# Linear attention with all tiles alike, TensorE's loop over two tiles

**Trace summary.** How to read it: one execution, slowest core, us unless ns; L and a number is a source line. 1 busy time by engine, 2 the same in 40 slices (tenths; PEclk the granted TensorE clock), 3 DMA queues, 4 the chain that set the end, 5 groups by cost and what they waited for, 6 DMA issues and landing times. The chain is left out here.

```text
span 2803.2 us, 76695 instructions
## 1 busy us (share of the span) xinstructions
PE 2665.2 (95%) x28304; PEld 2206.7 (79%) x28304; DVE 1700.0 (61%) x3562; ACT 1377.5 (49%) x3699; POOL 1313.8 (47%) x1627
## 2 busy tenths in 40 slices
PE   8997999999999999998499999999999999999997
PEld 6875877787887787776378888888888888888885
DVE  4434555555555555554457777777777777777765
ACT  3332323333333333332276766676667766766672
POOL 3442211111111111111367777777777777777764
PEclk9998999999999999999699999999999999999998
DMA  4432111111111111110311111111111111011100
GB/s 148 134 94 83 62 47 50 53 50 47 47 47 47 47 53 52 47 47 28 101 38 49 49 47 46 48 48 59 48 34 48 59 48 48 34 59 48 48 24 31
DMA packets 78982, 154.22 MB, mean 55 GB/s; under 512 B 16656, under 2 KB 16656, under 8 KB 78256
## 3 DMA queue, kind: packets, MB, share of 16 engines
q1 hardware_dynamic: 78768, 150.98, 17.1%
HBM read 101.47 MB, written 49.48 MB: 54 GB/s over the span
## 5 line engine op out<-in xcount | busy, mean ns | idle before, releaser
L1247 ACT ACTIVATE stage<-b_heads,b_shift,b_q_inv 128x121 f32<-128x121 f32 x1024 | 450.8, 465 | 60.0 <-DVE b_shift L1427 60.0
L1128 POOL TENSOR_TENSOR stage<-stage,b_inv 128x484 f32<-128x484 f32 x256 | 263.5, 1039 | 276.8 <-DVE b_inv L1436 276.8
L355 POOL TENSOR_TENSOR a_kv_prev<-a_kv_sum,a_own_head 128x264 f32<-128x264 f32 x96 | 72.4, 774 | 620.5 <-DVE a_kv_sum L458 393.7
L1260 ACT ACTIVATE b_pt<-b_tr 121x512 f32<-121x512 f32 x256 | 139.5, 599 | 194.3 <-PE b_tr L1475 194.3
L189 PE MATMUL b_proj<-b_wq_hi,b_xt_hi 128*128 128x512 f32 x512 | 215.9, 422 | 12.5 <-DVE b_xt_lo L1410 12.5
L1247 ACT ACTIVATION_READ_ACCUMULATOR stage<-b_heads,b_shift,b_q_inv 128x1 f32 x1024 | 223.2, 218 | 0.0
L1146 POOL TENSOR_TENSOR b_q_inv<-b_q_sum,b_half 128x16 f32<-128x16 f32 x64 | 213.5, 3336 | 0.0
L189 PE MATMUL b_proj<-b_wo_hi,b_ot_hi 128*128 128x512 f32 x512 | 212.7, 415 | 0.0
L1422 DVE TENSOR_REDUCE b_top<-b_heads 128x4 f32<-128x484 f32 x256 | 168.6, 659 | 62.5 <-PE b_heads L1494 62.5
L189 PE MATMUL b_proj<-b_wq_lo,b_xt_hi 128*128 128x512 f32 x512 | 203.8, 398 | 0.0
L189 PE MATMUL b_proj<-b_wq_hi,b_xt_lo 128*128 128x512 f32 x512 | 203.1, 397 | 0.0
(11 more groups left out here) (194 smaller groups left out, 7599.6 us busy)
## 6 DMA issues: line engine op xcount, KB each, us to landing
a_x_in<-in_x SPq DMA_DIRECT2D x64, 256.0 KB, 2.7
a_x_res<-in_x SPq DMA_DIRECT2D x64, 256.0 KB, 2.6
x_scratch<-a_x_out SPq DMA_DIRECT2D x64, 256.0 KB, 2.0
b_x_in<-x_scratch SPq DMA_DIRECT2D x64, 256.0 KB, 2.7
b_x_res<-x_scratch SPq DMA_DIRECT2D x64, 256.0 KB, 2.9
out<-b_y_out SPq DMA_DIRECT2D x64, 256.0 KB, 2.0
keys_scratch<-c_kt SPq DMA_DIRECT2D x16, 488.0 KB, 6.2
b_kt_stage<-keys_scratch SPq DMA_DIRECT2D x16, 488.0 KB, 5.8
```

Of the source, the lines that this page charges most:

```text
L1128: pool.tensor_tensor(prob[:, t.pair, slots, 0:KEYS], prob[:, t.pair, slots, 0:KEYS], inv[:, t.pair, slots].unsqueeze(2).broadcast_to([P, 4 ...
L1247: act.activation(prob[:, t.pair, n, 0:KEYS], heads.bank(t, f"sim{g}")[:, (n - 4 * g) * KPAD:(n - 4 * g) * KPAD + KEYS], ACT.Exp, bias=shif ...
L1260: act.activation(pt[0:KEYS, 4 * j:4 * j + 4], tr.bank(t, f"pt{j}")[0:KEYS, :].rearrange("p (h c) -> p h c", h=4), ACT.Copy).then_inc(pt_do ...
```

**Old kernel.**

| what | value |
|---|---|
| time, median of 3 runs | 2803.34 us (2799.14 to 2804.82) |
| the profiled execution's own time | 2804.91 us |
| its span | 2803.2 us |
| granted TensorE clock, mean | 0.981 of full speed |
| TensorE matmul (PE) busy | 2665.2 us, 95% |
| weight loads (PEld) busy, beside the matmuls | 2206.7 us, 79% |
| VectorE (DVE) busy | 1700.0 us, 61% |
| ScalarE (ACT) busy | 1377.5 us, 49% |
| GpSimd (POOL) busy | 1313.8 us, 47% |

**Task.**

```
q, k, v = x @ Wq.T, x @ Wk.T, x @ Wv.T          # x: layer norm of the input
phi_q, phi_k = elu(q) + 1, elu(k) + 1           # by head and chunk
kv = einsum('bhncd,bhnce->bhnde', phi_k, v);  zk = phi_k.sum(axis=3)
S_prev = cumsum of kv over the chunks before, zero at a batch's first chunk
Z_prev = the same of zk
A = where(tril, einsum('bhncd,bhnsd->bhncs', phi_q, phi_k), 0)
num = A @ v + phi_q @ S_prev
den = A.sum(-1) + phi_q . Z_prev + EPS
y = num / den;   return y @ Wp.T + bp
```

**Change tried.** Every tile of linear attention does the same work on every engine: the product with the state runs at a batch's first chunk too, on a state of zeros, and the key-value products run at its last chunk too; VectorE then writes zeros (no_sum) instead of a sum. phi_k has two buffers rather than four. VectorE forms the two quotients ahead of the maximum that makes phi_k, which waits for this step's key-value products. Counts of semaphores go by tiles, not by batches. TensorE's loop turns over two tiles, the other engines' over four.

```
@@ -63,14 +63,14 @@
 class Tile:
 
 
-    def __init__(self, base, off, total):
-        self.base, self.off, self.total = base, off, total
+    def __init__(self, base, off, total, turn=4):
+        self.base, self.off, self.total, self.turn = base, off, total, turn
 
     def __sub__(self, lag):
-        return Tile(self.base, self.off - lag, self.total)
+        return Tile(self.base, self.off - lag, self.total, self.turn)
 
     def __add__(self, lead):
-        return Tile(self.base, self.off + lead, self.total)
+        return Tile(self.base, self.off + lead, self.total, self.turn)
 
     def exists(self):
         return self.base is not None or 0 <= self.off < self.total
@@ -82,12 +82,12 @@
     def count(self, per_tile, extra=0):
 
         c = per_tile * self.off + extra
-        return c if self.base is None else self.base * (4 * per_tile) + c
+        return c if self.base is None else self.base * (self.turn * per_tile) + c
 
     def halves(self, per_use, extra=0):
 
         c = per_use * (self.off // 2) + extra
-        return c if self.base is None else self.base * (2 * per_use) + c
+        return c if self.base is None else self.base * (self.turn // 2 * per_use) + c
 
     def batch(self, per_batch=1, extra=0):
         c = per_batch * (self.off // 4) + extra
@@ -125,8 +125,8 @@
         if tile.base is None:
             return 0, self._items_before(tile.off, name, tile.total)
         lag = next(item[1] for item in self.order if item[0] == name)
-        near = WARM + (tile.off + lag) % 4 - lag
-        return 4 * len(self.order), self._items_before(near, name, tile.total) + len(self.order) * (tile.off - near)
+        near = WARM + (tile.off + lag) % tile.turn - lag
+        return tile.turn * len(self.order), self._items_before(near, name, tile.total) + len(self.order) * (tile.off - near)
 
     def bank(self, tile, name):
         return self.banks[self._number(tile, name)[1] % len(self.banks)]
@@ -166,17 +166,17 @@
     eng.sem_inc(passed, 1)
 
 
-def steps(eng, step, total, last_lag):
+def steps(eng, step, total, last_lag, per_turn=4):
 
 
     for s in range(WARM):
-        step(Tile(None, s, total))
+        step(Tile(None, s, total, per_turn))
     if total > WARM:
-        with eng.Fori(WARM // 4, total // 4) as turn:
-            for c in range(4):
-                step(Tile(turn, c, total))
+        with eng.Fori(WARM // per_turn, total // per_turn) as turn:
+            for c in range(per_turn):
+                step(Tile(turn, c, total, per_turn))
     for s in range(total, total + last_lag):
-        step(Tile(None, s, total))
+        step(Tile(None, s, total, per_turn))
 
 
 def split_matmul(pe, out, lhs_hi, lhs_lo, rhs_hi, rhs_lo, start=True, stop=True):
@@ -223,7 +223,7 @@
         neg = sb("a_neg", [P, 2, E])
         expo = sb("a_expo", [P, 2, E])
         phi_q = sb("a_phi_q", [P, 2, E])
-        phi_k = sb("a_phi_k", [P, 4, E])
+        phi_k = sb("a_phi_k", [P, 2, E])
 
 
         v_own = sb("a_v_own", [P, 2, GROUPS, HG, DV])
@@ -232,6 +232,7 @@
         att = sb("a_att", [P, HG, GROUPS, P])
         kv_sum = sb("a_kv_sum", [P, 2, GROUPS // 2, DV])
         kv_prev = sb("a_kv_prev", [P, GROUPS, GV])
+        no_sum = sb("a_no_sum", [P, GROUPS // 2, DV])
         den = sb("a_den", [P, HEADS])
         den_inv = sb("a_den_inv", [P, HEADS])
         y = sb("a_y", [P, 2, E])
@@ -269,10 +270,6 @@
         att_full, num_full, kv_full = sem("a_att_full"), sem("a_num_full"), sem("a_kv_full")
         dve_passed = sem("a_dve_passed")
 
-        def kv_items(t):
-
-            return t.batch(6, min(2 * t.chunk + 2, 6))
-
         block = ctx.enter_context(nc.Block())
 
         @block.sync
@@ -313,7 +310,10 @@
             pool.memset(own_head[:], 1.0).then_inc(ident_done, 1)
             pool.memset(half[:], -0.5).then_inc(ident_done, 1)
             pool.memset(eps[:], LN_EPS).then_inc(ident_done, 1)
-            pool.wait_ge(ident_done, 5)
+            pool.memset(no_sum[:], 0.0).then_inc(ident_done, 1)
+            for j in range(2):
+                pool.memset(kv_prev[:, 2 * j:2 * j + 2], 0.0).then_inc(kv_prev_done, 1)
+            pool.wait_ge(ident_done, 6)
             pool.affine_select(out=ident[:], in_=ident[:], compare_op=ALU.not_equal, fill=1.0, base=0,
                                pattern=[[-1, P]], channel_multiplier=1).then_inc(consts_done, 1)
 
@@ -347,9 +347,9 @@
                         pool.wait_ge(x_out_done, t.count(1, -1))
                     pool.tensor_tensor(x_bias[:, t.pair], x_res[:, t.pair], bias[:], ALU.add).then_inc(x_bias_done, 1)
                 t = s - LC
-                if t.exists() and t.chunk < TILES_PER_BATCH - 1:
+                if t.exists():
                     for j in range(2):
-                        pool.wait_ge(kv_sum_done, t.batch(6, 2 * t.chunk + j + 1))
+                        pool.wait_ge(kv_sum_done, t.count(2, j + 1))
 
                         pool.wait_ge(num_full, t.count(2, j + 1))
                         pool.tensor_tensor(kv_prev[:, 2 * j:2 * j + 2].rearrange("p g (h c) -> p g h c", h=HG),
@@ -410,7 +410,7 @@
                         act.wait_ge(ones_done, 1)
                     if t.after(2):
                         act.wait_ge(num_full, t.count(2, -2))
-                        act.wait_ge(kv_full, kv_items(t - 2))
+                        act.wait_ge(kv_full, t.count(2, -2))
                     act.activation(own, proj.bank(t, "v")[:].rearrange("p (a c) -> p a c", c=D1), ACT.Copy).then_inc(v_done, 1)
 
             steps(act, step, NTILES, LW)
@@ -445,16 +445,17 @@
 
             def running_sum(t, j):
 
-                if not t.exists() or t.chunk == TILES_PER_BATCH - 1:
-                    return
-                dve.wait_ge(kv_full, t.batch(6, 2 * t.chunk + j + 1))
+                if not t.exists():
+                    return
+                dve.wait_ge(kv_full, t.count(2, j + 1))
                 bank = kv_banks[j][:, 0:2 * DV].rearrange("p (g c) -> p g c", g=2)
-                if t.chunk == 0:
-                    if t.after(4):
-                        dve.wait_ge(kv_prev_done, t.batch(6, j - 1))
+                if not t.after(1):
                     dve.tensor_copy(kv_sum[:, j], bank).then_inc(kv_sum_done, 1)
+                    return
+                dve.wait_ge(kv_prev_done, t.count(2, j + 1))
+                if t.chunk == TILES_PER_BATCH - 1:
+                    dve.tensor_copy(kv_sum[:, j], no_sum[:]).then_inc(kv_sum_done, 1)
                 else:
-                    dve.wait_ge(kv_prev_done, t.batch(6, 2 * (t.chunk - 1) + j + 1))
                     dve.tensor_tensor(kv_sum[:, j], bank, kv_sum[:, j], ALU.add).then_inc(kv_sum_done, 1)
 
             def phi_max(t, j, name, out):
@@ -491,13 +492,13 @@
                     if t.after(2):
                         dve.wait_ge(tr.full, tr.filled(t - 2, "phi_q"))
                     phi_max(t, 0, "q", phi_q[:, t.pair])
-                t = s - LQ
-                if t.exists():
-                    if t.after(4):
-                        dve.wait_ge(kv_full, kv_items(t - 4))
-                    phi_max(t, 1, "k", phi_k[:, t.off % 4])
                 for j in range(2):
                     quotient(s - LC, j)
+                t = s - LQ
+                if t.exists():
+                    if t.after(2):
+                        dve.wait_ge(kv_full, t.count(2, -2))
+                    phi_max(t, 1, "k", phi_k[:, t.pair])
                 for j in range(2):
                     running_sum(s - LC, j)
                 t = s - LY
@@ -537,11 +538,8 @@
             def scores(t):
                 if t.after(1):
                     pe.wait_ge(y_done, t.count(2))
-                if t.chunk == 0:
-                    if t.after(4):
-                        pe.wait_ge(kv_sum_done, t.batch(6))
-                else:
-                    pe.wait_ge(kv_sum_done, t.batch(6, 2 * t.chunk))
+                if t.after(1):
+                    pe.wait_ge(kv_sum_done, t.count(2))
                 for g in range(GROUPS):
                     for h in range(HG):
                         rows = slice(D1 * h, D1 * (h + 1))
@@ -556,27 +554,24 @@
                 pe.wait_ge(att_done, t.count(HG, HG))
                 for g in (2 * j, 2 * j + 1):
                     at = (g - 2 * j) * GV
-                    if t.chunk > 0:
-                        pe.wait_ge(kv_prev_done, t.batch(6, 2 * (t.chunk - 1) + j + 1))
-                        for c in range(P // D1):
-                            queries = slice(D1 * c, D1 * (c + 1))
-                            pe.matmul(bank[queries, at:at + GV], phi_qt[:, t.pair, g, queries], kv_prev[:, g, :],
-                                      start=True, stop=False, tile_position=(0, D1 * c))
+                    pe.wait_ge(kv_prev_done, t.count(2, j + 1))
+                    for c in range(P // D1):
+                        queries = slice(D1 * c, D1 * (c + 1))
```

(17 more changed lines are left out.)

**Predicted.** The prediction took TensorE to bound the linear-attention stage, so added work is paid in full: 2803 + 22 (added work) + 10 (more loop turns) = 2835 us, range 2816 to 2850.

**After the run.** The kernel needs nearly the same time, 0.17% less.

The change makes the kernel slightly faster: 2798.64 us against 2803.47 us (medians of 20 runs each, taken together), ratio 0.9983, 95% interval 0.9976 to 0.9990. That is 4.8 us less, where 32 us more was forecast. The profiled execution after took 2798.18 us, its span is 2796.5 us.

A forecast was written before the change was run, and what follows sets the result against it.

The forecast's parts named there:

- the added work: Linear attention, 16 batches: state product at first chunks 0.94 us each, 15 us; unused key-value sums at last chunks 0.43 us, 7 us; together 22 us.
- TensorE bounds the stage: Linear-attention stage: TensorE waits for other engines only a few of some 1,090 us, so work added to its queue costs fully.
- Turning over two tiles makes 26 turns: some 10 us more.: TensorE's loop: 13 stops, 11.8 us, match 13 turns of four tiles, about 0.9 us each; 26 turns add some 10 us.
- the stop behind the jump back: Idle 0.67 us at the transposes of a_xn after TensorE's loop jumps back, taken to come at every turn.
- the second stop in the turn: 1.14 us within the first tile after the jump, in a dense run of small matmuls; counted as unchanged.
- The rival: TensorE's shorter loop body is not fetched again, both stops (about 30 us) vanish against 22 us added: about 2796 us; faster 0.09.
- The order on VectorE: Quotients ahead of the keys' maximum delay a_xn by some tenths of a microsecond at most; little more than 0.7 us waiting expected.

**Why the prediction was wrong.**

**The outcome.** The kernel became 4.8 us faster, where 32 us more was forecast, because the code of TensorE's loop over two tiles is small enough to stay with the engine, where the loop over four tiles was loaded anew in every turn and TensorE waited for it. Instruction loads in 700 us of the loop fell from 103 to none, and TensorE's idle time there from 20 us to nothing. With the loop over four tiles put back alone, 108 loads and three stops a turn returned and the kernel took 2850.88 us; with four tiles to a turn but a third less code (three of four heads of the masked products with v left out), loads and stops were gone again. Against this gain stands the added work.

**Right: TensorE bounds the stage and pays for the added work.** Forecast were 22 us for the state product at each batch's first chunk and the unused key-value sums at each last one. Issuing both products twice in all 64 tiles cost 75.3 us, so 16 tiles cost 18.8 us. The price read from the starts of the work was a little high: a last chunk's tile before took 16.46 us against 16.74 for a middle one, so its sums are worth 0.28 us and not 0.43.

**Wrong: "Turning over two tiles makes 26 turns: some 10 us more."** This step took the stop behind the jump back as a price of the jump, to be paid at each one, and counted the second stop in the turn as unchanged. Neither stop is the price of a jump: with the loop over two tiles TensorE has no listed wait from 388 to 1255 us, some 25 turns, though it jumps twice as often. Both went with the loads and came back with them: they were waits for code on its way. So both belonged in the sum as gains: the +10 us had the wrong sign, and the second stop was not unchanged but went too. The reading under it was also a little off: the 13 stops, 11.8 us together, were taken as one behind each jump, but the longest lies ahead of the loop, at the transposes of a_y. That leaves 12 stops with 9.6 us behind the loop's jumps:

```profile
363.18 0.66 PE L526 MATMUL a_tr<-a_ident,a_y 128*128 128x128 f32 x4 [2.22 <-issue]
```

With 18.8 us of added work and 4.8 us net, the change took back about 23.6 us elsewhere. The stops listed inside the loop before, from 386 to 1256 us, come to 13.3 us at the key-value products and 9.6 us behind the jumps, 22.9 us together. By the starts of the scores the gain in the loop is somewhat larger: four tiles became 0.98 us shorter (67.94 to 66.96) while their work grew by 1.16 us, 2.1 us a turn of four, some 28 us in 13 turns. Some 4 us are given back in the steps written out behind the loop: there the lead of the kernel after falls from 12.7 us (scores start at 1257.06 against 1269.74 us) to 8.3 us (the next stage's first transposes at 1337.68 against 1345.96 us).

**The rival was named and its price was close.** The prediction's strongest way to the other side was this mechanism: the shorter loop that is not fetched again, with 30 us of stops gone, 22 us of work and 2796 us; 2798.64 us were measured. That the sum came so near is in part luck, as both its terms were too large: about 23.6 us came back, since some 7 of the 30 us of stops lay outside the loop, and 18.8 us were paid. A faster kernel got a chance of 0.09. What would have raised it stood in the trace of the kernel before. Its cross-attention stage also loops over four tiles. From 1600 to 2600 us TensorE there has, in turns of 86.3 us, 2 x 7218 x 86.3 / 1000 = about 1,250 matmuls and weight loads a turn, and the view of the DMA queues has

```profile
q1 hardware_dynamic: 22933, 47.21, 14.4%
q8 instruction: 2, 0.03, 0.0%
```

with no listed wait of TensorE in that window. Both packets of code (q8) fall before 1650 us, so the eleven turns from there to 2600 us jumped back without a load and without a stop. Beside it stood the linear-attention loop, with about 2,170 matmuls and weight loads, ten code loads and two stops a turn. Those two loops side by side suggest that the code's size decides, and that a turn of half the size, about 1,160, falls on the side that does not load; the runs with the loop put back and with less code then showed it.

The Trainium skill, Runtime: NRT & Kernel Launch, section "Instruction fetch mechanics", says that TensorE's instruction memory holds 2,048 instructions (128 KiB) and is refilled in blocks of 16 KiB. The runs fit both sizes: loads come in packets of 16 KB; ten of them a turn, 160 KB, were loaded for the loop before; turns of about 1,160 (the changed kernel), 1,250 (cross attention), 1,400 (the added products twice) and 1,530 matmuls and weight loads (four tiles with less code) repeat without loads, while turns of about 2,170 (before) and 2,310 (four equal tiles) do not. Taken as the size up to which a turn's code stays loaded, that figure of the Trainium skill gives an estimate of about 2802 us: the loads go, and 2803 us lose the 22.9 us of stops in the loop and gain 22 us of work.

**The order on VectorE**, the quotients ahead of the maximum for the keys, was forecast to matter little. Alone in the kernel before it gave a ratio of 0.9990 (0.9981 to 1.0000), and the stops stayed.

**What to carry to other kernels.**

Idle time marked "issue" that repeated once a turn, with instruction loads on the DMA queues inside the loop, was here a wait for code. Where both show, compare the size of a turn with that of another loop in the same trace that runs without loads, and ask what a shorter turn would do before counting its jumps. Making tiles alike to get there is worth it only while the added work (here 18.8 us) stays below what the stops cost (here about 23.6 us), and it paid only together with the shorter loop: the same equal tiles took 52 us more with the long loop than with the short one.

**What the runs showed of the hardware.**

The price of a loop that is loaded anew did not grow in proportion to its size: a turn of about 2,310 matmuls and weight loads had 11 loads where one of about 2,170 had 10, but 39 us of stops in 700 us where that had 20. The loops stopped also far from the jump: in the key-value products, behind a run of small matmuls (127 of them in the 1.11 us from 666.84 to 667.95 us before, 8.7 ns each), and, with four equal tiles, once more in the v projection, 0.69 us at 647.60 us.
